# First attention of a decoder kernel: scores by pairs on two halves of the rows

**Trace summary.** The page is one execution under the profiler, slowest core; times in us unless marked ns, Lnnn a source line. Parts: engine busy times, 40 slices in busy tenths (PEclk is TensorE's granted clock), DMA queues, the critical chain, the costliest instruction groups (busy, mean ns, idle before and its releaser), DMA issues.

```text
span 394.2 us, 9226 instructions; the slowest of 8 cores (389.4 to 394.2 us)
## 1 busy us (share of the span) xinstructions
PE 358.5 (91%) x3611; PEld 305.0 (77%) x3611; DVE 275.2 (70%) x745; ACT 209.0 (53%) x560; POOL 48.8 (12%) x99
## 2 busy tenths in 40 slices
PE   6889989989789998999999999989998977999994
PEld 2345676777679897988798979787887777999994
DVE  3679659878655578947898999458677688345633
ACT  1477565575775355557923416354656464534441
POOL 0000121100000300202105222011102030000000
PEclk9999999999999999999969987999999999999998
DMA  7999600011400100000352000005710000000000
GB/s 196 299 241 310 228 2 2 0 15 23 160 2 2 54 2 1 2 2 2 153 150 77 3 3 2 0 3 98 171 55 0 2 3 0 2 2 0 16 2 13
DMA packets 20795, 22.62 MB, mean 57 GB/s; under 512 B 3216, under 2 KB 15760, under 8 KB 20752
## 3 DMA queue, kind: packets, MB, share of 16 engines
q1 hardware_dynamic: 20752, 22.03, 19.2%
HBM read 19.66 MB, written 2.36 MB: 56 GB/s over the span
## 4 chain that ended last, share of the span: by engine, by line
PE 66%; DVE 22%; ACT 5%; issue 4%; DMA 1%; POOL 1%; SPq 0%; POOLq 0%; DVEq 0%; ACTq 0%
PE bank L1438 12%; PE bank L899 6%; PE bank L1422 5%; PE bank L939 4%; ACT probs_mem L1216 3%; PE bank L918 3%; PE bank L964 3%; PE bank L1822 3%; PE bank L1805 3%; PE bank L902 3%; PE bank L975 2%; PE bank L949 2%; PE bank L1425 2%; PE bank L537 2%; PE bank L1426 2%
## 5 line engine op out<-in xcount | busy, mean ns | idle before, releaser
L1496 ACT ACTIVATE experts_hidden<-bank,experts_b 128x256 f32<-128x256 f32 x128 | 51.6, 473 | 33.5 <-PE bank L1427 18.8
L1438 PE MATMUL bank<-experts_w,experts_hidden 128*128 128x128 f32 x512 | 62.0, 275 | 0.0
L1438 PEld LDWEIGHTS bank<-experts_w,experts_hidden 128*128 128x128 f32 x512 | 60.6, 192 | 1.2 <-ACT experts_hidden L1496 0.4
L1587 DVE SCALAR_TENSOR_TENSOR experts_acc<-bank,experts_gates,experts_acc 128x128 f32<-128x128 f32 x64 | 19.7, 347 | 40.8 <-PE bank L1438 39.8
L1202 ACT ACTIVATE ctx_mem<-bank 128x512 f32<-128x512 f32 x32 | 19.3, 603 | 33.5 <-PE bank L949 33.5
L1422 PE MATMUL bank<-xT_all,experts_w 128*128 128x256 f32 x128 | 30.6, 382 | 0.0
L1422 PEld LDWEIGHTS bank<-xT_all,experts_w 128*128 128x128 f32 x128 | 23.2, 190 | 3.8 <-issue 0.6
L1214 ACT ACTIVATE probs_mem<-bank,cross_top 128x128 f32<-128x128 f32 x64 | 18.5, 393 | 12.2 <-DVE cross_top L1082 12.2
L1216 ACT ACTIVATE probs_mem<-bank,cross_top 128x128 f32<-128x128 f32 x64 | 22.7, 383 | 3.5 <-DVE cross_top L1082 3.5
L1082 DVE TENSOR_REDUCE cross_top<-bank 128x4 f32<-128x512 f32 x32 | 20.5, 683 | 5.3 <-PE bank L918 5.3
L1094 DVE TENSOR_TENSOR probs_mem<-probs_mem,cross_inv 128x512 f32<-128x512 f32 x32 | 22.2, 694 | 1.1
(11 more groups left out here) (245 smaller groups left out, 793.4 us busy)
## 6 DMA issues: line engine op xcount, KB each, us to landing
experts_w<-in_f_w SPq DMA_DIRECT2D x8, 512.0 KB, 8.4
experts_w<-in_f_w SPq DMA_DIRECT2D x16, 256.0 KB, 5.9
box_features<-geo_mem SPq DMA_DIRECT2D x2, 1024.0 KB, 5.7
cross_feats<-box_features SPq DMA_DIRECT2D x16, 128.0 KB, 3.2
experts_b<-in_f_b SPq DMA_DIRECT2D x2, 512.0 KB, 5.7
att_wq<-in_x_wq SPq DMA_DIRECT2D x1, 512.0 KB, 8.3
att_wk<-in_x_wk SPq DMA_DIRECT2D x1, 512.0 KB, 9.0
att_wv<-in_x_wv SPq DMA_DIRECT2D x1, 512.0 KB, 10.1
```

The lines of the kernel that those rows point to most:

```text
L1438: mm = pe.matmul(y_half(i)[:, t * D:(t + 1) * D], self.hid[:, i % 2, c, t * S:(t + 1) * S], self.w2[:, e, c, :], start=(c == 0), stop=(c = ...
L1496: act.activation(self.hid[:, i % 2, c, :], hidden_chunk(c), func, bias=self.b1[:, layer, e, c:c + 1]).then_inc(self.s_a, 1)
```

**Old kernel.**

- time, median of 3: 395.93 us (395.39 to 413.57)
- the profiled execution: 395.95 us, span of its slowest core 394.2 us
- busy share of the span: PE 91%, PEld 77%, DVE 70%, ACT 53%, POOL 12%
- span by slices: the first attention fills about 12 to 52 us of it
- chain that ended last: PE 66%, DVE 22%, ACT 5%, issue 4%
- 12 to 54 us: PE busy 38.06 us, DVE 31.80, ACT 26.22; granted clock 1.00

**Task.**

```python
q, k, v = x @ Wq.T + bq, x @ Wk.T + bk, x @ Wv.T + bv   # 16 heads, 4 key/value groups, 8 wide
q, k = rotate(q), rotate(k)                              # rope
s = einsum("hnd,gmd->hnm", q, k[group of h]) / sqrt(8)   # 128 x 128 per head
out = softmax(s) @ v
x = layernorm(x + out @ Wo.T + bo)
```

**Change tried.** A pair of heads is scored at once, in the quarters 0 and 2. Each half of the rows (64, two groups) has a bank of its own; four matmuls of 64 rows and 256 columns go to the two halves by turns. A bank now holds two heads of two groups instead of one head of four groups, so the transposes pick their blocks from both exponentials of the pair, and the waits follow: scores wait until both banks are empty, and turning waits for both exponentials.

```diff
--- before.py
+++ after.py
@@ -528,22 +528,30 @@
                 pe.transpose(bank_j[0][:, 0:S], kpad[:, :, :].rearrange("p h d -> p (h d)"),
                              core.ident[:, :]).then_inc(s_prj[0], 1)
 
-        def scores(b, i):
-            t, par = HG * b + i, b % 2
+        def scores(b, pair):
+
+            t, par = HG * b + 2 * pair, b % 2
             pe.wait_ge(s_mov[0], 2 * (b + 1))
             pe.wait_ge(s_mov[1], b + 1)
             if t >= 2:
-                pe.wait_ge(s_shift, t - 1)
-            pe.matmul(bank_s[i % 2][:, :], qT[:, par, i, :], kT[:, par, :, :].rearrange("p g n -> p (g n)"),
-                      start=True, stop=True).then_inc(s_scores, 1)
+                pe.wait_ge(s_shift, t)
+            for n in range(2):
+                for half in range(2):
+                    r = 64 * half
+                    mm = pe.matmul(bank_s[half][:, 2 * n * S:2 * (n + 1) * S], qT[r:r + 64, par, 2 * pair + n, :],
+                                   kT[r:r + 64, par, 2 * half:2 * half + 2, :].rearrange("p g n -> p (g n)"),
+                                   start=True, stop=True)
+                    if n == 1:
+                        mm.then_inc(s_scores, 1)
 
         def turn_probs(b, i):
-            t = HG * b + i
-            pe.wait_ge(s_exp, t + 1)
+            t, pair = HG * b + i, i // 2
+            pe.wait_ge(s_exp, HG * b + 2 * pair + 2)
             if t > 0:
                 pe.wait_ge(s_pT, t)
             for g in range(G):
-                mm = pe.transpose(bank_p[:, g * S:(g + 1) * S], probs[:, i, g, :], core.ident[:, :])
+                mm = pe.transpose(bank_p[:, g * S:(g + 1) * S], probs[:, 2 * pair + g // 2, 2 * (i % 2) + g % 2, :],
+                                  core.ident[:, :])
             mm.then_inc(s_turn, 1)
 
         def weigh_values(b):
@@ -600,8 +608,8 @@
                 return
             if k == 0 and g == 0:
                 pe.wait_ge(core.s_x, 16 * X_LOADS)
-            if k < NB:
-                scores(k, g)
+            if k < NB and g % 2 == 0:
+                scores(k, g // 2)
             if g == 0 and k >= 3:
                 turn_x(k - 3)
             if g == 0 and 2 <= k < NB + 2:
@@ -720,7 +728,7 @@
             t = G * b + g
             act.wait_ge(s_shift, t + 1)
             if t >= G:
-                act.wait_ge(s_turn, t - 3)
+                act.wait_ge(s_turn, G * (b - 1) + 2 * (g // 2) + 2)
             act.activation(probs[:, g, :, :].rearrange("p h n -> p (h n)"),
                            shifted[:, g % 2, :, :].rearrange("p h n -> p (h n)"), ACT.Exp,
                            scale=float(HD) ** -0.5).then_inc(s_exp, 1)
```

**Effect.** The kernel now needs 2.4% more time.

The changed kernel took 1.0237 times as long as the kernel before (95% interval 1.0212 to 1.0261), or about 9.4 us more: slower, outside the predicted range of 393.5 to 401.5 us.

The account below looks back on a forecast made before the run. The first attention was taken as bound by a chain of waits among TensorE, VectorE and ScalarE, later stages by TensorE. Batches' +1.0, +1.6, +1.1 and -1.6 us made net +2.1: 398.0 us, range 393.5 to 401.5.

Parts of the forecast that it names:

- the wait for both banks costs more than the faster matmuls save: First attention: scores, formerly one step ahead of VectorE, now wait until both banks are empty; net +2.1 us.
- a pair falls by 0.8 us: Scores on TensorE: each of eight pairs falls by about 0.8 us, from sixteen-pass times of 1.95 and 1.16 us.
- the longer order costs three batches 1.0, 1.6 and 1.1 us: First attention, batches 0, 1 and 2: later second pairs and value products add 1.0, 1.6 and 1.1 us.
- the fourth batch, beside full TensorE work, gives back 1.6 us: Batch 3, under cross-attention projections that keep TensorE full: -1.6 us, two pairs at 0.8.
- a lower clock was a side case, for which I gave 402 us: If TensorE's longer gaps lower its clock, the time is some 402 us; no separate chance given.

Follow-up runs that it names:

- one bank at a time: Changed kernel with each bank's two half-row matmuls in their own quarter, waiting only for their own bank; no ratio, four executions took 413.0 to 436.3 us.

**Why the prediction was wrong.**

The main cause of the 9.4 us: a pair of scores waits until both banks are empty, so VectorE's 4.1 us of maximum, subtraction, rotation, maximum and subtraction run with no scores beside them, and then the scores run with no VectorE beside them. TensorE is idle for 3.72 us there in the first batch. With the rotation alone (1.36 us) moved behind the point where the banks are empty, the kernel came from 1.0237 to 1.0071 times the time before. The loss has two parts, and the second hangs on the first: the longer order of work, 4.9 us to the first cross scores with the clock at 1.00, and TensorE's lower clock behind the gaps, of which matmuls that compute nothing, put into the gaps, gave 3.3 us back. The prediction put the first at 2.1 us and the second at nothing.

1. *That the wait for both banks costs more than the faster matmuls save*: right, and the decisive mechanism. The kernel before, with full rows and both heads of a pair scored at once, took 1.0373 times the time before.
2. *That a pair falls by 0.8 us*: right in TensorE's time. It took 1.13 us against 1.95 on full rows. Four full-row passes of 512 columns took 1.95 us, eight half-row passes of 256 columns on alternating halves 1.13. The Trainium skill, "TensorE: Matmul & The Clock Gate", Part 3, says that matmuls on different rows of the array run concurrently; the trace agrees. The kernel gets less than that: of a first pair's saving 0 to 0.4 us reached the second pair, since VectorE starts as soon as the first bank is full, which full rows reach 1.13 us behind the first scores and half rows 1.16.
3. *That the longer order costs three batches 1.0, 1.6 and 1.1 us*: the mechanism right, the sizes too small. The value product was put at 6.1 us behind a batch's first scores and came at 6.55. With the gaps filled and the clock at 1.00 the steps were 9.52, 10.55 and 10.64 us instead of 8.09, 8.57 and 8.57, so +1.4, +2.0 and +2.1, together 5.5 instead of 3.7. The worst was the third, which I took to be held by VectorE already: VectorE's chain got longer itself, as it now stands idle for each pair of scores. Its waits for scores were 5.7 us in all before (5 times, core 4) and 10.2 us in the changed kernel with its gaps filled (8 times, core 0, clock 1.00).
4. *That the fourth batch, beside full TensorE work, gives back 1.6 us*: mis-sized. At a clock of 1.00 the lag of 5.5 us fell only to 4.9. From the batch's first scores to the cross attention's first value projection it took 9.45 us before and 8.80 after. Behind that the batch gained nothing: from the start of this projection to the next transpose of a finished context it took 4.74 us both before and after, with TensorE idle in it for VectorE. Before the change the batch's last head was scored in this stretch (48.60 us), so taking it out of there saved nothing.
5. *That a lower clock was a side case, for which I gave 402 us*: the step that failed worst, since it was the usual case and came on top of a larger loss. In 12 to 17 us TensorE fell from 4.57 busy us to 1.46, a thinner stretch than any of this phase before, and all eight cores then lost clock (0.50 to 0.67 in 17 to 21 us). On core 4 that made the steps 1.6 and 2.8 us longer, and a further stretch of sixteen matmuls at 62.70 us took 3.24 us against 1.95 to 2.05 elsewhere. With the gaps filled the kernel came to 1.0153: 3.3 us back, and some was left in it, as four cores still lost clock (33.5 us instead of 32.6 to the first cross projection).

The sum as it should have stood: 4.9 us for the order and some 4.5 for the clock, of which I had written 2.1 and nothing. Of the 4.5 us, 3.3 are shown by filling the gaps; the rest is the difference to 9.4. Not shown is how this rest splits at the end of the kernel: the later stages have low-clock stretches of their own, also before (0.77 to 0.79 in 225 to 240 us on cores 0, 3 and 4), and they lie elsewhere in each kernel.

**What to carry to other kernels.**

Work that fills both of two banks at once gives up the double buffering between its producer and its consumer (the one fills a bank while the other empties its partner); compare what it saves in the producer (here 0.8 us a pair, of which the first pair of a batch passed on 0 to 0.4) with the whole of the consumer's work between the two fills (here 4.1 us), and move what isn't needed for emptying the banks behind it. Where a change makes an engine's work shorter but not its chain, look at how little TensorE is busy in each stretch: here a gap cost its own length, and then on most cores the clock of the work behind it.

**What was unexpected of the hardware.**

The clock didn't come back by TensorE being busy alone. With one bank at a time it was granted 0.50 from 17 to 34 us on core 4, while TensorE's records fill 7.00 of 7.00 us; on cores 1 and 5 the mean was still 0.50 from 36 to 50 us. In the changed kernel, whose halves alternate, it fell twice on core 4 in this phase and was back at about 21 and 34.5 us, some 3.5 and 7 us after the fall. With one bank at a time the half-row matmuls ran one after another, in the changed kernel two at a time. With the early gap filled, the kernel with one bank at a time kept 1.00 on six of eight cores; on the two others the clock fell at 13 us and was back before 20 us, behind the 18 full-row filling matmuls (14.5 to 18.8 us). Whether this difference is the cause was not tested by itself. The Trainium skill, "TensorE: Matmul & The Clock Gate", Part 1, says that sustained activity releases the clock; these 17 us of full records at 0.50 differ from that, and here the records decide.
